# Reading the small PSUM banks between the two halves of a step, in a fused Perceiver block on one core

## What was changed

The order in which TensorE issues its work is unchanged, and so are all operations. ScalarE took both exponentials of a step, then the copy of the head's sums, the banks and the jobs; now it takes the first exponential, the banks, the second exponential, the copy and the jobs. VectorE took its first reduction, the jobs, the second reduction and the banks; now it takes the first reduction, the banks, the second reduction and the jobs. So VectorE's jobs move from the middle of the step to its end.

```diff
@@ ScalarE
-            def exp_step(T):
-                for half in range(2):
-                    i = 2 * T + half
-                    act.wait_ge(s_s, i + 1)
-                    f(prob[:, T % 2, half * 512:(half + 1) * 512], ps_s[:, i % 2, :], ACT.Exp).then_inc(s_exp, 1)
+            def exp_half(T, half):
+                i = 2 * T + half
+                act.wait_ge(s_s, i + 1)
+                f(prob[:, T % 2, half * 512:(half + 1) * 512], ps_s[:, i % 2, :], ACT.Exp).then_inc(s_exp, 1)
@@
-                        exp_step((b * NH + h) * STEPS + s)
+                        T = (b * NH + h) * STEPS + s
+                        exp_half(T, 0)
+                        for what in BANKS[b].get((h, s), []):
+                            work(b, what)
+                        exp_half(T, 1)
                         if s == 0 and (b or h):
                             copy_sums(b * NH + h)
-                        for what in beside(b, h, s):
+                        for what in JOBS[b].get((h, s), []):
                             work(b, what)
@@ VectorE
                         if U < B * NH * UNITS:
                             reduce_unit(U)
-                        for what in JOBS[b].get((h, s), []):
+                        for what in BANKS[b].get((h, s), []):
                             work(b, what)
                         if U < B * NH * UNITS:
                             reduce_unit(U + 1)
-                        for what in BANKS[b].get((h, s), []):
+                        for what in JOBS[b].get((h, s), []):
                             work(b, what)
```

## The computation

```python
def xattn(x, z, Wq, Wkv, Wo):              # x (4,256,256), z (4,4096,128)
    Q = (x @ Wq.T).reshape(B, xN, 16, 16)
    KV = (z @ Wkv.T).reshape(B, zN, 2, 16, 16)
    attn = jnp.einsum('bqhd,bkhd->bhqk', Q, KV[:, :, 0]) * SCALE
    attn = jax.nn.softmax(attn, axis=-1)
    O = jnp.einsum('bhqk,bkhd->bqhd', attn, KV[:, :, 1]).reshape(B, xN, 256)
    return O @ Wo.T

def mamba(x, ...):
    xp, z = jnp.split(x @ in_proj_w.T, 2, axis=-1)
    xa = silu(conv4(xp) + conv_b)
    dl, Bm, Cm = split(xa @ x_proj_w.T)
    delta = softplus(dl @ dt_proj_w.T + dt_proj_b)
    # h = exp(delta*A)*h + delta*xa*B_t ;  y = sum_n h*C_t   over 256 positions
    y = (scan(...) + D * xa) * silu(z)
    return y @ out_proj_w.T

def ffn(x, w_gate, w_up, w_down):          # bitlinear: 8-bit rows, ternary weights
    h = jnp.square(relu(bitlinear(x, w_gate))) * bitlinear(x, w_up)
    return bitlinear(h, w_down)

x = x + xattn(layernorm(x), ctx, ...)
x = x + mamba(layernorm(x), ...)
x = x + ffn(layernorm(x), ...)
```

## The kernel as it stood

| | before |
|---|---|
| time, median of 3 runs | 1482.84 us (1478.4 to 1485.88) |
| profiled execution, its own time | 1485.87 us |
| its span | 1484.1 us, mean granted TensorE clock 0.908 |
| PE busy | 1234.3 us (83%) |
| DVE busy | 1191.1 us (80%) |
| ACT busy | 946.8 us (64%) |
| POOL busy | 596.0 us (40%) |
| chain that ended last, by engine | PE 44%, DVE 41%, ACT 7% |

### Profiler output for the unedited kernel

One profiled execution on the slowest core, in us unless ns is written; L12 is line 12 of the kernel. 1 busy time (PEld: TensorE's weight loads), 2 busy tenths in 40 slices (PEclk: granted clock), 3 DMA queues, 4 the chain that ended last, 5 costly groups with the idle time before them and its releaser, 6 DMA issues.

```text
span 1484.1 us, 23896 instructions
## 1 busy us (share of the span) xinstructions
PE 1234.3 (83%) x8776; PEld 567.8 (38%) x8786; DVE 1191.1 (80%) x2071; ACT 946.8 (64%) x1838; POOL 596.0 (40%) x292
## 2 busy tenths in 40 slices
PE   4499999999988888989888878989897878995354
PEld 3144444445433334435443333444542323343112
DVE  5777888777589989887589998878569999872995
ACT  3267777777776656666876756666876666575432
POOL 1611000211268868211248987411227777200550
PEclk9689999999899889999989988999998988997797
DMA  5666556556444443445344534434544444201120
GB/s 169 100 108 100 96 101 97 90 84 134 71 89 97 95 90 79 71 67 125 66 90 98 104 77 90 79 71 94 91 75 80 81 78 71 30 8 51 47 53 7
DMA packets 74708, 122.69 MB, mean 83 GB/s; under 512 B 18464, under 2 KB 51872, under 8 KB 67552
## 3 DMA queue, kind: packets, MB, share of 16 engines
q1 hardware_dynamic: 74592, 121.16, 43.1%
HBM read 66.44 MB, written 1.18 MB: 46 GB/s over the span
## 4 chain that ended last, share of the span: by engine, by line
PE 44%; DVE 41%; ACT 7%; issue 4%; POOL 3%; SPq 1%; DMA 1%; DVEq 0%; POOLq 0%
DVE mx L1011 14%; PE ps_s L583 10%; PE ps_o L595 10%; PE ps_m L571 9%; DVE hs L1178 7%; DVE wbuf L1178 6%; PE misc L615 3%; PE misc L636 2%; ACT prob L756 2%; PE misc L623 2%; PE misc L655 2%; DVE mrow L1023 2%; POOL xbuf L911 1%; DVE xa L1076 1%; PE misc L676 1%
## 5 line engine op out<-in xcount | busy, mean ns | idle before, releaser
L1011 DVE TENSOR_REDUCE mx<-ps_m 128x1 f32<-128x512 f32 x1024 | 672.3, 682 | 191.9 <-PE ps_m L571 189.5
L756 ACT ACTIVATE prob<-ps_s 128x512 f32<-128x512 f32 x1024 | 591.3, 598 | 358.6 <-PE ps_s L583 352.2
L571 PE MATMUL ps_m<-kp,qp 96*128 96x512 bf16 x1024 | 417.5, 409 | 89.5 <-DVE mx L1011 71.4
L583 PE MATMUL ps_s<-qp,kp 98*128 98x256 bf16 x2048 | 416.7, 287 | 18.8 <-ACT prob L756 16.8
L595 PE MATMUL ps_o<-prob,v_all 128*17 128x256 f32 x4096 | 337.9, 404 | 0.4 <-ACT prob L756 0.4
L583 PEld LDWEIGHTS ps_s<-qp,kp 98*128 98x128 bf16 x2048 | 160.2, 100 | 340.1 <-ACT prob L756 215.6
L911 POOL TENSOR_TENSOR xbuf<-u_s,bc 128x1024 f32<-128x1024 f32 x56 | 136.1, 2431 | 212.4 <-DVE u_s L1150 105.9
L937 POOL TENSOR_TENSOR kpart<-krest,kpart 128x512 bf16<-128x512 f32 x59 | 78.7, 1333 | 269.5 <-ACT kpart L788 237.6
L571 PEld LDWEIGHTS ps_m<-kp,qp 96*128 96x128 bf16 x1024 | 103.2, 101 | 156.4 <-DVE mx L1011 109.2
L595 PEld LDWEIGHTS ps_o<-prob,v_all 128*17 128x17 f32 x4096 | 68.8, 96 | 170.1 <-issue 122.3
L930 POOL TENSOR_TENSOR krest<-krest,kpart 128x512 f32<-128x512 f32 x28 | 32.4, 1157 | 241.7 <-ACT kpart L779 241.7
(11 more groups left out here) (169 smaller groups left out, 1182.2 us busy)
## 6 DMA issues: line engine op xcount, KB each, us to landing
kp<-kpart SPq DMA_DIRECT2D x384, 128.0 KB, 3.4
ctx_c<-in_ctxT SPq DMA_DIRECT2D x120, 256.0 KB, 3.6
bc<-bc_scratch SPq DMA_DIRECT2D x128, 128.0 KB, 3.4
wo_s<-in_woR SPq DMA_DIRECT2D x64, 128.5 KB, 3.2
qp<-qpart SPq DMA_DIRECT2D x384, 8.0 KB, 3.2
wbuf<-in_winT SPq DMA_DIRECT2D x4, 1024.0 KB, 6.1
x_next<-in_x SPq DMA_DIRECT2D x4, 256.0 KB, 5.1
kp<-in_wgT SPq DMA_DIRECT2D x1, 1024.0 KB, 8.2
```

What stands on the lines that cost most here:

```text
L571: mm(ps_m[:, U % 3, :], qp[0:SROWS, slot, t * P:(t + 1) * P], kp[0:SROWS, slot, c * 512:(c + 1) * 512], start=True, stop=True).then_inc(s_ ...
L583: last = mm(ps_s[:, i % 2, j * NQ:(j + 1) * NQ], kp[0:MROWS, slot, k * P:(k + 1) * P], qp[0:MROWS, slot, :], start=True, stop=True)
L756: f(prob[:, T % 2, half * 512:(half + 1) * 512], ps_s[:, i % 2, :], ACT.Exp).then_inc(s_exp, 1)
L1011: v.tensor_reduce(mx[:, head % 2, u // NC, u % NC:u % NC + 1], ps_m[:, U % 3, :], AX_X, ALU.max).then_inc(s_red, 1)
```

## A guess before measuring

TensorE bounds attention-only stretches, VectorE those with Mamba states; neither moves. Mixed stretches gain about 15 us, less about 4 us for later jobs and some 3 us for query reads: about 8 us net, 1475 us (1457 to 1496 us).

## Timing with the edit

Slower: a run takes 0.59% more time than it did.

| | before | changed |
|---|---|---|
| time, median of 10 runs each | 1483.97 us (1477.06 to 1488.32) | 1492.26 us (1491.06 to 1493.11) |
| ratio | | 1.0059, 95% interval 1.0040 to 1.0077 |
| profiled execution: its time, span, clock | 1485.87 us, 1484.1 us, 0.908 | 1492.56 us, 1490.8 us, 0.908 |

The account below looks back on a forecast made before the run.

Parts of the forecast that it names:

- The forecast's sum: Mixed stretches: about 15 us gained, against about 4 us for VectorE's later jobs and some 3 us for query reads; net about 8 us.
- The stretches where only attention runs should not move: Attention-only stretches: TensorE is busy all 40 of 40 us and its order is unchanged, so no time should change.
- A second exponential no longer has bank reads queued behind it: Mixed stretches: no bank reads between a second exponential and the next first one; bears on part of 16.8 us of waits.
- Banks come free sooner: Mixed stretches: small banks free half a step sooner; bears on 7.2 us of K waits and 4.7 us for the up product.
- the 15 us of gain: Mixed stretches: gain counted as an upper half of 28.7 us of waits for K, the up product and exponentials.
- VectorE's jobs end a reduction later: Normalised and quantised hidden rows, two places in each of three batches: about 0.65 us later each, about 4 us lost.
- The 71.4 us of waits for reductions: TensorE's waits on reductions: mostly VectorE's load, which stays, so no gain was expected from them.
- ScalarE waits for the last state scan: ScalarE's reads of the queries wait for that scan and hold up a second exponential: some 3 us lost over three batches.
- The strongest way to the other side: Mid-step waits for late fills delay second exponentials and reductions: 0.1 us in half of 512 steps, about 1500 us; slower by over 0.5%: 0.22.
- The rival: ScalarE and VectorE wait mid-step for late fills, giving about 1500 us; slower by over 0.5% was given 0.22.

## Looking back

### Why the prediction was wrong

The forecast was a gain of 0.5%, to 1475 us. The kernel took 1492.3 us beside 1484.0 us, slower by 0.59% (0.40 to 0.77%). The time lay within the range given (1457 to 1496 us), on the wrong side.

**The main cause.** In the first step of each head ScalarE also copies the finished sums of the head before (probabilities times values), behind its second exponential, and TensorE's next output projection waits for that copy. Reading the small banks between the two exponentials put the copies of a block of keys (K), and in three heads of each batch but the first a second read, ahead of it. TensorE's waits for the sums rose from 0.7 to 14.0 us, while its waits for K, 7.2 us, ended. With that first step alone put back on ScalarE, and all else changed, the kernel took 1481.1 us, where the changed one takes 1492.3 us (0.9982 of the kernel before, 0.9956 to 1.0007): the loss was gone. With only ScalarE's order changed it took 1491.0 us (1.0044, 1.0021 to 1.0067): the loss was there. The forecast's sum had no term for this: it asked what no longer stands behind ScalarE's exponentials, and not what now stands ahead of the copy of the sums.

**Which reads.** Not K's by themselves: moved alone in the kernel before, they gave 1480.9 us (0.9969, 0.9944 to 0.9995), where 8.6 us of waits for the sums came with the end of 7.2 us of waits for K. With only the other reads of the first step put back behind the sums (normalised rows, a gate block with its square, hidden rows; nine reads in the whole run) the changed kernel took 1477.2 us (0.9944, 0.9916 to 0.9972). With only K put back it took 1486.0 us (0.9989, 0.9962 to 1.0016). So the loss needs both in the queue. In head 14 of the second batch K's two copies, the gate's block and its square came ahead of the sums, and the projection waited 1.12 us; without the gate it did not wait. With those nine reads left behind the sums, the same change is a gain of 0.56%, about the 0.5% that was forecast; that it comes from the forecast's terms was not tried.

**What stays open.** That the order of ScalarE's reads in the first step makes the loss is shown by the times of these kernels. How the loss reaches the end is shown in part. TensorE's waits for the sums and K together rose by 6.1 us (13.3 less 7.2), beside a loss of 8.3 us. In the first batch the time follows them head by head (3.4 us). In heads 12 to 15 of the later batches the profiled execution lost 12.3 us, but putting the first step back gave back only 2.4 us of it, and with VectorE's order alone changed 6.3 us were lost there: most of that is not the first step's. Heads 4 to 11 of the later batches, in which no kernel waited for the sums, took from 504.6 to 521.3 us over the ten kernels' profiled executions, so a few us there can't be laid to any one order.

The clock moved as well. TensorE's mean granted clock over the runs was 0.909 in the changed kernel, as in the kernel before (0.907 to 0.909), and 0.915 with the first step, or the nine reads, put back; by the working in the last section that is about 18 us less at the lower of its two levels, an estimate. With VectorE's order alone it was 0.914, and the time no shorter. Whether shorter waits raised the clock, or the clock is a cause beside them, was not tried.

Putting the nine reads back took 5.2 us off TensorE's waits for the sums and 15 us off the time (17 us by the two ratios to the kernel before). The two profiled executions differ by 6.0 us, and heads 12 to 15 by 6.9 us; but that profile is of an execution of 1486.6 us, where the median is 1477.2 us, so about 9 us were not seen in a trace; that execution had a clock of 0.910, the other five 0.913 to 0.918.

Step by step (the forecast's steps in short):

- *The stretches where only attention runs should not move, since TensorE is busy throughout and its order is unchanged.* This step failed first. It took a full engine for one that nothing can delay. In the first batch, heads with two copies of K took 0.46 us more each, with a wait of 0.41 us for the sums; heads with one copy did not. The slack ahead of the copy lay between the two.
- *A second exponential no longer has bank reads queued behind it, which frees part of 16.8 us of waits.* The step looked at ScalarE's queue for exponentials alone. That wait fell by only 2.5 us, to 14.3 us, and the reader that mattered, the copy of the sums, was in the same queue and not in the sum. This is the error that decided the sign.
- *Banks come free sooner: 7.2 us of waits for K, 4.7 us for the up product.* Half right. The K wait went to zero, but in heads 14 and 15 it was exchanged for the wait for the sums (in head 14 of the second batch 1.03 us for 1.12 us). The up product's wait rose to 6.1 us. Of the 15 us of gain counted from these waits and the exponentials', 8.3 us came (7.2 and 2.5, less 1.4).
- *VectorE's jobs end a reduction later where TensorE soon waits for them, about 4 us.* Right in kind, too small: 1.8 us more for the normalised rows and 4.6 us more for the quantised hidden rows. With the quantising put back the kernel took 1487.1 us (1.0030, 1.0014 to 1.0046), 5.2 us less, at an interval that touches the changed kernel's, and its waits for the quantised rows fell only to 9.2 us.
- *The 71.4 us of waits for reductions are VectorE's load and stay.* They rose to 80.7 us, while the waits for the transposed maximum, which the sum left out, fell from 22.8 to 8.5 us.
- *ScalarE waits for the last state scan before it reads the queries, some 3 us.* Right: TensorE's wait behind that read went from nothing to 2.4 us.
- *The strongest way to the other side: both engines wait in the middle of a step for a fill.* The waits came (VectorE's for the projections 19.6 us in place of 4.0 us), but not the cost. With the first step put back on ScalarE, VectorE still waited 13.0 us for them, and the kernel was not slower than before. With VectorE's order alone changed it took 1486.2 us (1.0014, 0.9991 to 1.0036). The rival named the right side for a wrong reason.

**Why VectorE's half gave nothing.** The traces show gains that were handed back. With VectorE's order alone changed, TensorE's waits for the transposed maximum fell by 12.4 us, to 10.4 us, and those for the reductions rose by 10.3 us, to 81.7 us. In the changed kernel VectorE no longer waited 7.9 us for GpSimd's inputs to its scans, but the same 96 scans took 187.3 us in place of 175.6 us. The scan rows (busy us, mean ns, idle before), of the kernel before and then of the changed one:

```profile
L1178 DVE TENSOR_TENSOR_SCAN hs<-wbuf,xbuf 128x512 f32<-128x512 f32 x48 | 96.2, 2004 | 0.8 <-POOL xbuf L911 0.8
L1178 DVE TENSOR_TENSOR_SCAN wbuf<-wbuf,xbuf 128x512 f32<-128x512 f32 x48 | 79.5, 1655 | 7.9 <-POOL xbuf L911 7.9
```

```profile
L1181 DVE TENSOR_TENSOR_SCAN hs<-wbuf,xbuf 128x512 f32<-128x512 f32 x48 | 100.2, 2088 | 1.3 <-issue 0.8 <-POOL xbuf L914 0.5
...
L1181 DVE TENSOR_TENSOR_SCAN wbuf<-wbuf,xbuf 128x512 f32<-128x512 f32 x48 | 87.1, 1815 | 0.2
...
L1181 DVE TENSOR_TENSOR_SCAN wbuf<-ps_m,xbuf 128x512 f32<-128x512 f32 x16 | 18.6, 1205 | 0.4 <-PE ps_s L706 0.4
```

They ran beside GpSimd's instructions for 125.0 us of their time, in place of 109.7 us (overlaps of the records, summed). The longer scans did not cause the loss: with the nine reads put back the kernel took 1477.2 us, with scans of 187.1 us in its profiled execution. That one is the price of the other is not shown by a run of its own.

### What to carry to other kernels

When work is moved within one engine's order, list everything that it now stands ahead of, and ask of each item who waits for it: the item to fear is a rare one (here one copy in eight steps) that feeds an engine with no slack. A wait that a move removes is worth its row only if the move does not put the same waiter behind something else; the same instruction, the output projection, waited for K before and for the sums after. And an engine that is busy throughout a stretch is the one that a small new wait does lengthen: 0.41 us of wait became 0.46 us of time in each such head.

### What the runs showed of the hardware

A scan with both inputs in SBUF took 1.21 us on average where no GpSimd instruction overlapped it (23 of 96 in the kernel before) and 2.02 us, at most 3.3 us, where one did (73 of 96). The 32 scans with their decays in PSUM took at most 1.224 us, although 28 of them overlapped GpSimd. The Trainium skill's page "SBUF — State Buffer" (section "SBUF: two separate sides") says that VectorE instructions with two SBUF inputs and GpSimd instructions that read SBUF lock one pair of ports for a whole instruction, and the other waits; this trace agrees, with the numbers above.

The kernel before ran between 1477.3 and 1490.5 us in 31 runs on one chip. Its runs under 1480 us had a mean granted TensorE clock of 0.910 to 0.913, those above 1489 us one of 0.903 to 0.905. The clock has two levels, 2.4 and 1.2 GHz, so 0.008 less is about 24 us more at the lower one (2 x 0.008 x 1484 us, an estimate). In the trace of the kernel before, the clock is at the upper level from 83 to 384 us, where TensorE hardly pauses, and after that it falls again and again, above all in the stretches where VectorE's reductions hold TensorE up (0.87 from 480 to 520 us). Which is cause and which effect in the spread of a kernel's runs was not tried.
